# First edge stage of a graph network kernel: TensorE's second layer one step later

### Which function is being tuned?

```
h = attn * concat([xn[col], edge_attr])          # 128 + 64 features
h = relu(ln(h @ w1 + b1) * g1 + be1)             # 256 features
h = relu(ln(h @ w2 + b2) * g2 + be2)             # 128 features
flow = segment_sum(where(mask, h, 0), row)       # one sum per node and direction
```

### Which lines change?

The lags of six operations grow by one step, with all that stands behind them in the data's order: on PE `second_product` from 8 to 9 and `node_sum` from 10 to 11, on ACT `squares2` and `deviation2` from 9 to 10, on DVE `invert2`, `norm2`, `shift2` and `relu2` from 10 to 11 and the four additions from 11 to 12. The one-hot comparisons move along, on POOL and DVE from 7 to 8, because their ring has four places. `turn_v`, `relu1` and all of the first layer stay. The order inside each engine's turn is the same. In `relu1` a wait is taken out: that `second_product` has read this half of `h_t` two steps earlier now lies on PE ahead of the `turn_v` for which `relu1` waits anyway.

```diff
-            pipeline(pool, STEPS, WINDOW, [(0, gather), (7, compare)])
+            pipeline(pool, STEPS, WINDOW, [(0, gather), (8, compare)])
...
-            pipeline(pe, STEPS, WINDOW, [(4, turn_ea), (8, second_product), (10, node_sum), (7, turn_v),
+            pipeline(pe, STEPS, WINDOW, [(4, turn_ea), (9, second_product), (11, node_sum), (7, turn_v),
                                          (4, first_product)])
...
                 engine.wait_ge(v_turned, s.n(1, 1))
-                if s.trip is not None or s.at >= 2:
-                    engine.wait_ge(v2_in_psum, s.n(1, -1))
...
-            pipeline(act, STEPS, WINDOW, [(4, scale_lot), (8, relu1), (9, squares2), (9, deviation2), (4, copy_ea),
+            pipeline(act, STEPS, WINDOW, [(4, scale_lot), (8, relu1), (10, squares2), (10, deviation2), (4, copy_ea),
                                           (5, squares1), (6, deviation1)])
...
-            pipeline(dve, STEPS, WINDOW, [(10, invert2), (3, turn_lot), (10, norm2), (6, variance1), (5, floor_lot),
-                                          (11, add0), (10, shift2), (11, add1), (5, join), (11, add2), (7, invert1),
-                                          (7, compare), (11, add3), (10, relu2), (7, norm1)])
+            pipeline(dve, STEPS, WINDOW, [(11, invert2), (3, turn_lot), (11, norm2), (6, variance1), (5, floor_lot),
+                                          (12, add0), (11, shift2), (12, add1), (5, join), (12, add2), (7, invert1),
+                                          (8, compare), (12, add3), (11, relu2), (7, norm1)])
```

### What does the profiler show before the change?

One profiled execution on the slowest core, in us unless ns is written; L12 is line 12 of the kernel. 1 busy time (PEld: TensorE's weight loads), 2 busy tenths in 40 slices (PEclk: granted clock), 3 DMA queues, 4 the chain that ended last, 5 costly groups with the idle time before them and its releaser, 6 DMA issues. The chain is left out here.

```text
span 6813.4 us, 115730 instructions
## 1 busy us (share of the span) xinstructions
PE 4582.3 (67%) x23637; PEld 3065.5 (45%) x23638; DVE 4315.9 (63%) x9695; ACT 2790.6 (41%) x11262; POOL 3891.1 (57%) x3928
## 2 busy tenths in 40 slices
PE   1444444443787777777787886765666565999998
PEld 1233323332676666666676754222222222455444
DVE  5555555555666666666666745665666665888888
ACT  2111111111565555556555633221222211877877
POOL 2555555555665555555555513655565554877877
PEclk9666666666798888888888955888888888989988
DMA  7222222222222222222222402322332226000000
GB/s 276 74 86 86 80 80 85 86 77 65 90 80 69 73 69 73 69 71 73 70 70 72 64 26 67 90 80 79 83 84 81 81 78 69 4 5 4 5 4 5
DMA packets 273623, 474.45 MB, mean 70 GB/s; under 512 B 94855, under 2 KB 177978, under 8 KB 273098
## 3 DMA queue, kind: packets, MB, share of 16 engines
q0 software_dynamic: 116224, 244.56, 14.1%
q1 hardware_dynamic: 144742, 188.90, 9.4%
q10 hardware_dynamic: 12132, 35.42, 1.3%
HBM read 375.78 MB, written 92.87 MB: 69 GB/s over the span
## 5 line engine op out<-in xcount | busy, mean ns | idle before, releaser
L1050 POOL DMA_INDIRECT e_u<-u_table,e_rec x932 | 948.8, 1018 | 918.2 <-DVE e_v L1234 680.6
L1650 PE MATMUL m_p_q<-m_q,m_onehot 128*128 128x512 f32 x1864 | 981.5, 680 | 590.4 <-DVE m_onehot L1674 436.4
L1618 POOL DMA_INDIRECT m_q<-x_table,m_rec x932 | 918.3, 985 | 635.9 <-issue 264.2
L700 POOL DMA_INDIRECT records<-b_stage,b_islot x832 | 823.9, 990 | 799.7 <-DVE b_islot L881 565.1
L1694 DVE TENSOR_TENSOR mix_sum<-mix_sum,m_p_q 128x512 f32 x932 | 638.0, 685 | 489.0 <-issue 250.9
L1650 PEld LDWEIGHTS m_p_q<-m_q,m_onehot 128*128 128x128 f32 x1864 | 390.7, 219 | 1180.5 <-issue 1146.7
L1634 ACT ACTIVATE m_q<-m_q,m_rec 128x160 f32<-128x160 f32 x932 | 322.5, 416 | 1243.6 <-DMA m_q<-x_table,m_rec 1112.6
L774 PE MATMUL b_p_all<-b_terms,b_onehot 128*128 128x49 bf16 x4992 | 317.9, 207 | 718.0 <-issue 646.4
L1968 ACT ACTIVATE f_prod<-f_p_u,f_agg 128x64 f32<-128x64 f32 x3136 | 683.4, 380 | 163.9 <-PE f_p_u L1879 148.8
L1192 ACT ACTIVATE e_h_t<-e_p_turn,gb 128x512 f32<-128x512 f32 x466 | 337.1, 773 | 778.2 <-remote 403.7
L845 DVE TENSOR_TENSOR b_sel<-b_p_all,b_masks 128x784 f32<-128x784 f32 x208 | 202.8, 975 | 703.4 <-remote 683.0
(11 more groups left out here) (297 smaller groups left out, 9826.7 us busy)
## 6 DMA issues: line engine op xcount, KB each, us to landing
b_line_b<-edge_lines SPq DMA_DIRECT2D x52, 1024.0 KB
records<-b_pad_rec ACTq DMA_DIRECT2D x1, 33984.0 KB, 92.5
e_rec<-records SPq DMA_DIRECT2D x59, 576.0 KB
m_rec<-records SPq DMA_DIRECT2D x59, 576.0 KB
b_features<-in_edge_attr_dram SPq DMA_DIRECT2D x207, 128.0 KB
e_u<-u_table,e_rec POOLq DMA_INDIRECT x932
m_q<-x_table,m_rec POOLq DMA_INDIRECT x932
records<-b_stage,b_islot POOLq DMA_INDIRECT x832
```

What stands on the lines that cost most here:

```text
L700: nc.gpsimd.indirect_dma_start(dram["rec"], bass.IndirectOffsetOnAxis(ap=islot[0:rows, r, j:j + 1], axis=0), stage[0:rows, r, j, :], None) ...
L1050: nc.gpsimd.indirect_dma_start(u[:, r, j, :], None, dram["u"], bass.IndirectOffsetOnAxis(ap=index[:, q, j, R_COL:R_COL + 1], axis=0)).then ...
L1618: nc.gpsimd.indirect_dma_start(q[:, r, j, 0:QROW], None, dram["x1"], bass.IndirectOffsetOnAxis(ap=index[:, g, j, R_COL:R_COL + 1], axis=0))\
L1650: nc.tensor.matmul(p_q[s.slot(SUMS) * T + j][:, :], onehot[:, s.slot(SUMS), j, :], q[:, r, j, Q_X:QEND], start=True, stop=True).then_inc(s ...
```

### What were the times without the change?

| | |
|---|---|
| median of three runs | 6750.06 us (6743.65 to 6773.5) |
| profiled execution | 6815.12 us, of which the span is 6813.4 us |
| first edge stage, first to last `join` | 1732.9 to 3916.0 us, 233 steps |
| busy share over the span | PE 67%, DVE 63%, POOL 57%, ACT 41% |
| granted TensorE clock, mean | 0.794 |

### What happened to the run time?

The kernel now needs 3.5% less time.

On one chip, in turns with the kernel before, the changed kernel took 6516.12 us (median of 4 runs, 6500.06 to 6557.0); the kernel before took 6758.6 us (4 runs, 6743.65 to 6773.5). The ratio is 0.965, with a 95% interval of 0.960 to 0.970: 3.5% faster. The forecast was 6525 us, 3.3%.

What follows compares the result with a forecast made beforehand. PE's wait for `relu1` in a one-step ring was taken as the bound. Gains of 221 us in the loop and 11 us elsewhere, less 5, made 227 us, 3.3%: 6525 us, range 6400 to 6670 us.

Steps and rivals of the forecast that it cites:

- The ring: One-step loop of `turn_v`, `relu1`, `second_product`, `node_sum`, next `turn_v`; PE waits 298.0 us before L1110, 1.51 us a step.
- The cover for `relu1`: `second_product` and `node_sum` ahead of `turn_v`, 3.4 us, hide `relu1` with 1.0 to 1.5 us to spare.
- Rival 3: Nothing changes: `turn_v` waits for `relu1` as `second_product` did; 6750 us, chance 0.06.
- What is late next: `node_sum` waits for `relu2`; next `join` 7.3 to 8.0 us after the last, ordinary turn taken as 7.85 us.
- lots: In one turn of four, ACT's table loads and Exp make `copy_ea` up to 1.4 us late, 0.35 us spread over four.
- The sum for the loop: The loop's 197 steps fall from 9.32 to 8.2 us each, 221 us gained.
- The loop's jump: PE stands before `turn_ea` with "issue" twelve times in the loop, 64.7 us in all, left as it is.
- The ends: Outside the loop, 36 steps go from 7.9 to 7.6 us, 11 us gained; one extra second-layer turn costs 5 us.
- The clock: The stage's granted clock rises from 0.86 to over 0.93, as PE waits little.
- Rival 1: PE's late signal is work, not idle time; turns 8.85 us with lots, 93 us gained, about 6655 us; chance 0.18.
- Rival 2: The late signal moves to `first_product`, delaying `join`; 89 us slower, about 6840 us; chance 0.06.
- The bounds: Best 6375 us, loop steps at 7.48 us; worst 6670 us, slow turns losing half their 2.69 us wait, 0.4 a step.

Runs made afterwards that it cites:

- experiment 5: Three kernels made from the changed one: one indirect DMA a step (ratio 0.952), plain loads instead (0.932), four DMAs of 64-byte rows (0.963).
- e2: Kernel before with only the wait in `relu1` taken out, all lags as before: 6824.59 us, ratio 0.998.
- e3: Kernel before with its lags, PE's list reordered so `second_product` comes last, behind `first_product`: 6715.92 us, ratio 0.984.
- e8: Changed kernel with one plain 512 KB load a step by SyncE in place of POOL's four indirect DMAs: 6373.38 us, ratio 0.932.
- e6: Changed kernel with `node_sum`, comparisons and additions one step later and `norm1` ahead of `compare` on DVE: 6635.29 us, ratio 0.982.
- e9: Changed kernel with `node_sum`, comparisons, additions one step later; DVE's turn ends `invert1`, `join`, `norm1`, `add2`, `add3`, `compare`, `relu2`: 6716.86 us, ratio 0.981.

### Why was the prediction right?

*The ring.* It was the one named. Why `relu1` was late in the slow turns was not seen: its signal came beside POOL's gathers (experiment 5), and the prediction took POOL for nothing. The lags alone take its wait away (298.0 to 13.9 us), and without them taking out the wait in `relu1` does nothing (e2). The cover for `relu1` held: ahead of `turn_v` there are 0.3 us of idle time in 193 steps. Rival 3 is out. What I argued for moving squares, norm and sums, that each keeps its distance at no cost, fits e3, where they don't move and ACT waits 191.6 us.

*What is late next.* `relu2` ahead of `node_sum`, as worked out. The turn was forecast at 7.85 us plus 0.35 for lots, 8.2; without "issue" at L1075 it is (1614.7 - 26.3) / 192 = 8.27. That this came out is in part luck, for the terms were off and cancelled. The plain turn is 8.17, not 7.85: I took the signal behind `first_product` from the fast turn and the slow one as nothing to 0.93 us, and it is 1.19; and 0.60 us, not 0.3, pass between `relu2` and `node_sum`; from `turn_v` to `first_product` it is 1.07, not 1.44. The 0.35 for lots hardly shows; that `copy_ea` has time now that ordinary turns wait for `relu2` is my reading and was not tested. The ring through POOL, of the same 8.2 us, was not in the prediction at all.

*The sum for the loop.* Before (1859.7 - 64.7) / 192 = 9.35 us, so 1.08 us a step, 207 us; forecast 1.12 x 192 = 215.

*The loop's jump* was the term that failed in size: I left it at 64.7 us, it fell to 26.3, 38 us more gained. PE in time at a jump, before and then after:

```profile
2258.55 0.30 PE L1075 MATMUL e_p_ea<-ident,e_rec 128*65 128x128 f32 x1 [2.51 <-issue]
2261.26 0.80 PE L1075 MATMUL e_p_ea<-ident,e_rec 128*65 128x128 f32 x3 [2.41 <-issue]
2262.89 0.60 PE L1110 MATMUL e_p_v<-b2t,ones 3*128 x1 [0.83 <-issue]
2263.42 3.78 PE L1114 MATMUL e_p_v<-w,e_h_t 128*128 x16
```

```profile
2994.58 0.62 PE L1075 MATMUL e_p_ea<-ident,e_rec 128*65 128x128 f32 x4 [2.10 <-issue]
2996.22 0.38 PE L1110 MATMUL e_p_v<-b2t,ones 3*128 x1 [1.02 <-issue]
2996.53 3.68 PE L1114 MATMUL e_p_v<-w,e_h_t 128*128 x16
```

There were two gaps of 2.4 to 2.5 us and now there is one of 2.1; over the loop, whose twelve trips have 11 jumps between them, 22 gaps became 11. Why the second went was not tested. Both are followed by a product at the lower clock.

*The ends.* Forecast +11 - 5 = 6 us, measured 24.3 in this profile and 19.5 in the second one. The written-out turns gained more than I gave them.

*The clock* rose from 0.86 to 0.98, as forecast (over 0.93).

*Rival 1* (the late signal is work of TensorE) fails: its idle time at L1110 went, its turn fell to 8.17 and not 9.2 us, and e8 shows the signal of the same matmuls on time. By the page cited, Perfetto Trace Analysis of the Trainium skill, the semaphore waits for PSUM's acknowledgement; whether that comes late beside POOL's gathers or the signal behind it, no run shows. *Rival 2* had the right place and too high a price: `join` does wait longer (76.7 us in 197 steps before, 117.9 in 193 after), and the signal comes after 1.19 us where I had up to 0.93, but it needed 1.1 us more than in my sum.

In all 207 + 38 + 24 = 269 us in the stage, forecast 227. The time itself came within 9 us of 6525, closer than the stage did: the stage gained 42 us more than forecast, and the medians show 242 us of the profile's 308.6.

*The bounds.* The worst case was added up wrongly. Half of a 2.69 us wait in every second turn is 0.67 us a step and not 0.4, 132 us and a bound near 6620 us; the result lies on the same side of both.

### What carries over to other kernels?

Where one engine waits for a result that another makes in the same turn, give the consumer one more turn of distance and move all that reads its output by the same step; moving the consumer alone only hands the wait to the reader. Before the next such move, write out the whole ring behind it, with the buffers that exist once and every entry between two links in the other engine's list: three reorderings failed here on such a link, e3 on `squares2`, e6 and e9 on the additions. Where a signal comes late, look at what the other engines start just ahead of it, and measure from there: a fixed distance points to a ring that the waits alone don't show. An experiment that takes work away also moves the work that is left, so look at the durations of all lines before its time is read.

### What was not expected of the hardware?

- Where POOL had started an indirect DMA in the 2 us ahead of it, the modelled end of TensorE's product was followed by `join` only after 1.19 us (changed kernel, 127 joins), 2.10 us behind the DMA's start; with none there the median was 0.26 us, in the kernel before too (50 joins each way).
- A sixteenth of the bytes made no difference to that: 1.01 us, against 1.19 and 1.00 in two profiles with whole rows.
- With one gather a step, VectorE's `norm1` beside POOL's DMA and comparison took about 2.2 us in 116 of 192 steps and about 1.2 us in 59, at the same distances.
- Four added products with 3 rows in TensorE's idle time left the granted clock at 0.86. In the changed kernel 1.98 and 1.39 us of idle time in the two turns shown (1.25 us in the mean) go with a clock of 0.98, and the jump's 2.10 and 1.02 us, close together, with a product at half speed (3.68 against 2.05 us).
